# Shared expert's down projection in three f32r passes, laid behind its gate and up, with the skip weights loaded first

## The chip, the cores and the metric

The kernel runs on one core of one Trainium2 chip. The metric is the device time of one execution in microseconds; less is better. All inputs are in HBM in float32, and so is the output.

The core's engines have queues of their own, each in program order, and meet at semaphores: PE (TensorE, matmuls and transposes), DVE (VectorE), ACT (ScalarE), POOL (GpSimd) and SP (SyncE), which only issues transfers here.

## The reference

`x` is 8 x 128 x 256 (batch, channel, position). It goes through two gated branches. The first is a long convolution between products of context channels; the second is a mixture of 32 experts, 4 for a token, with 128 places for each, beside one shared expert with 704 hidden columns.

```
k = v = ctx_2048;  q = layernorm(x)
kv[b,i,j,h,:]  = k[b,h,i,:] * v[b,h,j,:]                    # 16 heads of 8 channels
out            = causal_conv(kv, ssm_kernel[h]) + kv * D[h]   # D: the skip weights
x = x + tanh(g_xattn) * sum_i out[b,i,j,h,:] * q[b,h,i,:]
z = rmsnorm(layernorm(x)) * w_norm                            # 1024 tokens of 256
routed = top 4 of 32 experts by softmax(z @ w_router), at most 128 tokens each,
         weight * (silu(z @ w_gate[e]) * (z @ w_up[e])) @ w_down[e]
shared = sigmoid(z @ w_shared_gate) * ((silu(z @ sw_gate) * (z @ sw_up)) @ sw_down)
x = x + tanh(g_ffn) * (layernorm(x) + routed + shared)
```

## The kernel before, in words

**First branch.** The convolution of a head is two matmuls of PE with a Toeplitz matrix `toep` (`unit`, L894 to L910). A unit is one head for four of the eight batch rows; there are 16 units for each of the two groups of rows, 32 in all. Its right side are the products `kv`, which `product` (L252) makes for four heads at a time in three instructions of 128x512. Before, DVE makes them for the first eight heads of group 0 and POOL makes all others (`pairs`, L286). The skip weights `D` are added to the diagonal of `toep`: ACT builds diagonal matrices `diag` from them (`diagonal`), and POOL adds these (`add_skip`, L280; pieces 0 and 1 are two heads each, then four heads each). DVE multiplies each unit's result by `q` (`unit_mul`, L604 and L606) and sums over `i` (`unit_sum`, L614), or for eight of the units POOL sums.

**Between the branches.** For each group of four rows: PE transposes the sums (`out_T`), DVE adds them to `x_sb` (`add_out`, L620) and takes statistics (`out_stats`, L626; `out_ask`, L632 to L635), ACT takes roots (`roots`, L420) and makes the normalised rows `z` (`rows`, L425), PE transposes them (`rows_T`, L931), ACT copies them to `xnT`, and PE makes the router's logits (`logits`, L940). DVE then chooses experts and ranks the tokens (`choose`, `place`, `slot_rows`). POOL scales the rows (`scale_rows`, L333), which go out to `z_scratch`, and fetches an expert's tokens by their row numbers (`gather`).

**The shared expert** works on 512 tokens at a time and on the 704 hidden columns in six chunks, five of 128 and one of 64, so chunks `v` = 0 to 5 are for the first half and 6 to 11 for the second (`CH` = 6). `sh_gu(v)` (L968) is gate and up in 12 f32r matmuls of 512 columns: the operands were split into a part `hi`, rounded to f32r, and the rest `lo`, and `PARTS` names the three passes hi*hi, hi*lo and lo*hi. ACT applies silu (`sh_silu`, L472), DVE multiplies by up into one of two buffers `sa` (`sh_mul`, L741), and `sh_dn(v)` (L991) is the down part in f32, for each of four token blocks one matmul of 256 columns, which runs as two instructions on PE. `sh_y` (L749) adds its sums to `x_sb`. Chunks 0 to 5 lie between the two branches' steps, chunks 6 to 11 behind the expert loop; in that tail DVE also adds the routed experts' rows (`add_rows`, L858, eight instructions each time). Before, the tail's order on PE is `sh_gu(6)`, `sh_gu(7)`, and then in turn `sh_dn(v)`, `sh_gu(v+2)`.

**The expert loop** between them (L1054 to L1087 on PE) has 32 steps.

The order on each engine is written out by hand in one function for each; there is no scheduler. Each buffer's reuse is guarded by a semaphore, for instance in `sh_mul`:

```
                if v >= 2:
                    dve.wait_ge(sdn_done, v - 1)
                V.tensor_tensor(sa[0:m, v % 2], sg[0:m, v % 2], B_UP[v % 2][0:m], ALU.mult).then_inc(sa_ready, 1)
```

## Time and profile before

| | before |
|---|---|
| median of 3 runs | 216.48 us (216.4 to 220.5) |
| the profiled execution | 217.74 us, its span 215.7 us |
| PE busy | 188.1 us (87%) |
| DVE busy | 130.9 us (61%) |
| POOL busy | 123.3 us (57%) |
| ACT busy | 81.2 us (38%) |
| mean granted clock of PE | 0.968 of full speed |
| PE down part (L1000), 96 instructions | 22.7 us |
| DMA | 42.59 MB, mean 197 GB/s |

The span is the time from the first to the last instruction of the profiled execution; that execution took 217.74 us as a whole, and it lies 1.26 us above the median. Shares of busy time are means over the whole span, and each stage has its own limit: one sees which from the busy tenths, and then from the timeline of that stage, where a row gives the start, the time, the engine, the line and, in brackets, how long the engine stood idle before it and who released it. Times of several instructions in one row (x4) are taken together. PE's rows overlap a little, since matmuls are pipelined.

### The profile page before, as it was taken

Reading aid. Unit: us, or ns where it says so; the run is one execution under the profiler, and the core shown is the slowest. Engines: PE = TensorE matmul, PEld = TensorE weight load, DVE = VectorE, ACT = ScalarE, POOL = GpSimd, SP = SyncE. Lnnn points to the kernel's source line nnn. Section 1 sums busy time; section 2 is a strip of 40 time slices with the busy share of each in tenths; the row PEclk is TensorE's granted clock in tenths of the full one; section 3 lists DMA queues with packets and bytes.
Section 4 is the critical chain, followed back from the end, with each engine's and each line's share of the span. In section 5 each row is a group of like instructions: output and inputs, shape, how many; then the busy total and the mean of one; then the engine's idle time right before and its main releaser. Section 6 shows DMA issues by size and latency. Waiting matters only on the chain.

```text
span 215.7 us, 3022 instructions
## 1 busy us (share of the span) xinstructions
PE 188.1 (87%) x900; PEld 143.0 (66%) x900; DVE 130.9 (61%) x352; ACT 81.2 (38%) x190; POOL 123.3 (57%) x140
## 2 busy tenths in 40 slices
PE   0098699883899699999999999999999998999991
PEld 0074366551577588878777777777777775888860
DVE  0889999999979897963425322232322233038885
ACT  2560158000482628520346444434444442811110
POOL 3289909999665608117777777777777543300000
PEclk9999759999699999999999999999999999999996
DMA  5899999500059982203359999998943211199602
GB/s 126 319 397 379 262 325 384 199 5 0 0 174 289 296 267 81 100 0 97 97 127 319 307 323 316 310 300 307 308 155 111 85 42 48 67 301 350 228 0 97
DMA packets 21263, 42.59 MB, mean 197 GB/s; under 512 B 3078, under 2 KB 14283, under 8 KB 21248
## 3 DMA queue, kind: packets, MB, share of 16 engines
q1 hardware_dynamic: 17600, 34.05, 48.3%
q0 software_dynamic: 3072, 8.08, 11.8%
q10 hardware_dynamic: 576, 0.27, 0.6%
q8 instruction: 7, 0.11, 0.2%
q14 instruction: 8, 0.07, 0.1%
HBM read 32.22 MB, written 10.49 MB: 198 GB/s over the span
## 4 chain that ended last, share of the span: by engine, by line
PE 70%; DVE 9%; POOL 9%; ACT 4%; issue 4%; DMA 3%; ACTq 0%; DVEq 0%; POOLq 0%
PE bank L1066 18%; PE bank L1087 13%; PE bank L987 11%; PE bank L1000 8%; POOL kv L257 7%; PE bank L909 6%; PE bank L1054 4%; PE bank L1078 3%; DMA skip_sb<-in_L_xattn_D 3%; PE bank L910 3%; POOL toep L284 2%; PE bank L940 2%; DVE x_sb L858 1%; DVE stats L626 1%; DVE prod L604 1%
## 5 line engine op out<-in xcount | busy, mean ns | idle before, releaser
L343 POOL DMA_INDIRECT y_scratch<-toep,row_to x32 | 32.3, 1009 | 16.9 <-ACT toep L490 10.4
L338 POOL DMA_INDIRECT toep<-z_scratch,row_of x32 | 31.9, 997 | 15.3 <-issue 7.9
L909 PE MATMUL bank<-kv,toep 128*128 128x384 f32 x64 | 30.9, 568 | 9.2 <-DVE prod L606 7.8
L756 DVE TENSOR_TENSOR act_u<-act_g,bank 128x176 f32<-128x176 f32 x32 | 10.8, 338 | 41.0 <-ACT act_g L484 41.0
L1066 PE MATMUL bank<-wgu,xeT 128*128 128x352 f32 x80 | 27.0, 460 | 0.0
L1000 PE MATMUL bank<-sdn,sa 128*128 128x256 f32 (+1 forms) x96 | 22.7, 381 | 0.0
L257 POOL TENSOR_TENSOR kv<-ctxT 128x512 f32<-128x512 f32 x18 | 22.6, 1284 | 0.1
L1087 PE MATMUL bank<-wdn,toep 88*128 88x256 f32 x80 | 20.8, 381 | 1.0 <-DVE toep L762 1.0
L762 DVE COPY toep<-bank 88x256 f32<-88x256 f32 x32 | 13.5, 421 | 13.4 <-PE bank L1078 13.4
L987 PE MATMUL bank<-xs_hi,sgu_hi 128*128 128x512 f32 (+1 forms) x48 | 20.4, 424 | 0.3 <-DVE prod L606 0.3
L909 PEld LDWEIGHTS bank<-kv,toep 128*128 128x128 f32 x64 | 11.7, 216 | 13.5 <-issue 10.2
L606 DVE TENSOR_TENSOR prod<-bank,qT 128x256 f32<-128x256 f32 x32 | 20.4, 638 | 0.0
L490 ACT ACTIVATE toep<-bank 128x256 f32<-128x256 f32 x32 | 12.3, 384 | 21.5 <-PE bank L1087 17.2
L910 PEld LDWEIGHTS bank<-kv,toep 128*128 128x128 f32 x64 | 13.6, 213 | 10.2 <-issue 3.0
L604 DVE TENSOR_TENSOR prod<-bank,qT 128x128 f32<-128x128 f32 x64 | 20.2, 397 | 0.1
L1000 PEld LDWEIGHTS bank<-sdn,sa 128*128 128x128 f32 (+1 forms) x96 | 17.8, 189 | 3.1 <-issue 0.3
L1087 PEld LDWEIGHTS bank<-wdn,toep 88*128 88x128 f32 x80 | 14.9, 189 | 6.5 <-DVE toep L762 1.5
L484 ACT ACTIVATE act_g<-bank 128x176 f32<-128x176 f32 x32 | 10.2, 318 | 23.7 <-PE bank L1066 23.5
L987 PE MATMUL bank<-xs_hi,sgu_lo 128*128 128x512 f32 (+1 forms) x48 | 18.8, 391 | 0.0
L987 PE MATMUL bank<-xs_lo,sgu_hi 128*128 128x512 f32 (+1 forms) x48 | 18.7, 390 | 0.0
L910 PE MATMUL bank<-kv,toep 128*128 128x192 f32 x64 | 17.4, 357 | 0.0
L1066 PEld LDWEIGHTS bank<-wgu,xeT 128*128 128x128 f32 x80 | 13.8, 193 | 4.2
(121 smaller groups left out, 326.8 us busy)
## 6 DMA issues: line engine op xcount, KB each, us to landing
wgu<-in_w_gate_up SPq DMA_DIRECT2D x10, 704.0 KB
kv<-in_w_gate_up SPq DMA_DIRECT2D x6, 704.0 KB
y_scratch<-zeros SPq DMA_DIRECT2D x1, 4096.0 KB, 25.7
...
```

The costliest lines, as they stand in the source:

```text
L257: eng.tensor_tensor(kv[:, (g * HC + hc) % KR, n * LO * LO:(n + 1) * LO * LO].rearrange("p (i j) n -> p i j n", i=LO), rows.unsqueeze(2).br ...
L338: nc.gpsimd.indirect_dma_start(xe[:, e % RX], None, z_dram, bass.IndirectOffsetOnAxis(ap=row_of[:, e:e + 1], axis=0)).then_inc(in_xe[e % R ...
L343: nc.gpsimd.indirect_dma_start(y_dram, bass.IndirectOffsetOnAxis(ap=row_to[:, e:e + 1], axis=0), ye[:, e % RY], None, bounds_check=TOPK * ...
L604: V.tensor_tensor(to[:, 0:LO, :, n * LO:(n + 1) * LO].rearrange("p j n i -> p j i n"), o[:, n * LO:(n + 1) * LO], q[:, n * LO:(n + 1) * LO ...
L606: V.tensor_tensor(to[:, LO:HD].rearrange("p j n i -> p j i n"), o[:, LO:].rearrange("p i j n -> p j i n"), q.unsqueeze(1).broadcast_to((P, ...
L762: V.tensor_copy(aT[:, e % 2].rearrange("p c t -> p (c t)"), bank[4 + e % 2][0:HALF, 0:2 * P]).then_inc(at_ready, 1)
L909: T.matmul(o, toep[:, h, 0:P], pairs, start=True, stop=False)
L910: T.matmul(o[:, :, QB:NC], toep[:, h, P:2 * P], pairs[:, :, 0:QB], start=False, stop=True).then_inc(unit_done, 1)
L987: last = T.matmul(to[v % 2][0:m], sgu[w][:, n, c, i * P:i * P + m], xs[a][:, c], start=(c == 0 and k == 0), stop=(c == 1 and k == 2))
L1000: last = T.matmul(B_ACC[j // 2][:, (j % 2) * D:(j % 2 + 1) * D], sa[0:m, v % 2, j * P:(j + 1) * P], sdn[0:m, i], start=(i == 0 and j % 2 = ...
L1066: last = T.matmul(bank[u][:, 0:2 * F].rearrange("p (n f) -> p n f", n=2), xeT[:, u, c], slot_gu(e // 2 % SLOTS)[:, u, :, c], start=(c == 0 ...
L1087: last = T.matmul(bank[7][:, 0:D], aT[:, e % 2, c], slot_dn(e // 2 % SLOTS)[:, e % 2, c], start=(c == 0), stop=(c == 1))
```

## The change

Six things change; the program is otherwise the same.

1. ACT's queue issues the transfer of the skip weights ahead of that of `x`.
2. The three products of heads 4 to 7 of group 0 go from DVE to POOL, which makes them ahead of its third `add_skip`. PE's waits follow.
3. The down weights `sdn` are split: ACT copies them to `sdn_hi` (128x1280 and 64x256), after PE's last `out_T`, and POOL makes `sdn_lo` by subtraction, between its work for group 0 and for group 1.
4. Each chunk of `sa` is split too: `sh_hi(v)` on ACT, then `sh_lo(v)` on DVE (128x512). The buffer `sa` comes free by `sar_ready` instead of `sdn_done`.
5. `sh_dn(v)` is 12 f32r matmuls of 256 columns instead of 4 in f32.
6. In the tail PE runs `sh_gu(v+2)` ahead of `sh_dn(v)`.

```diff
             add_skip(0)
             add_skip(1)
-            add_skip(2)
-            for hc in range(2, HC):
+            for hc in range(1, HC):
                 pairs(0, hc, (0, 1, 2))
                 add_skip(hc + 1)
...
             token_numbers(0)
+            for n in range(2):
+                pool.wait_ge(sdn_hi_ready, n + 1)
+                part = (slice(0, whole), slice(whole, CH))[n]
+                m = (P, FS - whole * P)[n]
+                nc.gpsimd.tensor_tensor(sdn_lo[0:m, part], sdn[0:m, part], sdn_hi[0:m, part].bitcast(F32),
+                                        ALU.subtract).then_inc(sdnr_ready, 1)
             scale_rows(1)
...
+            act.dma_start(skip_sb[:], skip).then_inc(in_skip, 16)
             act.dma_start(x_sb[:, GB:QB], x[:, GB:QB]).then_inc(in_x[1], 16)
-            act.dma_start(skip_sb[:], skip).then_inc(in_skip, 16)
...
+            def sh_hi(v):
+                m = rows_of(v % CH)
+                act.wait_ge(sa_ready, v + 1)
+                if v >= 2:
+                    act.wait_ge(sdn_done, v - 1)
+                A(sar[0][0:m, v % 2], sa[0:m, v % 2], ACT.Copy).then_inc(sa_hi_ready, 1)
...
             A(primed[:, 1:2], primed[:, 0:1], ACT.Sqrt)
+            act.wait_ge(unit_read, LAST)
+            sh_hi(0)
+            sh_hi(1)
+            act.wait_ge(oT_out, 4)
+            act.wait_ge(in_sdn, 32)
+            A(sdn_hi[:, 0:whole], sdn[:, 0:whole], ACT.Copy).then_inc(sdn_hi_ready, 1)
+            A(sdn_hi[0:FS - whole * P, whole], sdn[0:FS - whole * P, whole], ACT.Copy).then_inc(sdn_hi_ready, 1)
             roots(1)
...
                 if v >= 2:
-                    dve.wait_ge(sdn_done, v - 1)
+                    dve.wait_ge(sar_ready, v - 1)
...
+            def sh_lo(v):
+                m = rows_of(v % CH)
+                dve.wait_ge(sa_hi_ready, v + 1)
+                V.tensor_tensor(sar[1][0:m, v % 2], sa[0:m, v % 2], sar[0][0:m, v % 2].bitcast(F32),
+                                ALU.subtract).then_inc(sar_ready, 1)
...
             def sh_dn(v):
                 i, m = v % CH, rows_of(v % CH)
-                pe.wait_ge(sa_ready, v + 1)
+                pe.wait_ge(sar_ready, v + 1)
                 if v == 0:
                     pe.wait_ge(unit_read, LAST)
-                    pe.wait_ge(in_sdn, 32)
+                    pe.wait_ge(sdnr_ready, 2)
...
                 for j in range(QB):
-                    last = T.matmul(B_ACC[j // 2][:, (j % 2) * D:(j % 2 + 1) * D], sa[0:m, v % 2, j * P:(j + 1) * P], sdn[0:m, i],
-                                    start=(i == 0 and j % 2 == 0), stop=(i == CH - 1 and j % 2 == 1))
+                    for k, (w, a) in enumerate(PARTS):
+                        last = T.matmul(B_ACC[j // 2][:, (j % 2) * D:(j % 2 + 1) * D], sar[a][0:m, v % 2, j * P:(j + 1) * P],
+                                        sdnr[w][0:m, i], start=(i == 0 and j % 2 == 0 and k == 0),
+                                        stop=(i == CH - 1 and j % 2 == 1 and k == 2))
...
             for v in range(CH, 2 * CH):
-                sh_dn(v)
                 if v + 2 < 2 * CH:
                     sh_gu(v + 2)
+                sh_dn(v)
```

Where instructions stand on their engines is seen in three places. The first is DVE at the start of the first branch, before; L257 is `product` and L604 and L606 are the first unit's product:

```order
L767 TENSOR_SCALAR q_sb<-x_sb,rq,nbq 128x256 x2
L257 TENSOR_TENSOR kv<-ctxT 128x512 x2
L772 COPY qT<-bank 128x128x4
L257 TENSOR_TENSOR kv<-ctxT 128x512 x2
L604 TENSOR_TENSOR prod<-bank,qT 128x4x4x8 x2
L606 TENSOR_TENSOR prod<-bank,qT 128x4x8x8
```

The same place in the changed program, where these lines are L261, L634 and L636:

```order
L803 TENSOR_SCALAR q_sb<-x_sb,rq,nbq 128x256 x2
L261 TENSOR_TENSOR kv<-ctxT 128x512 x2
L808 COPY qT<-bank 128x128x4
L634 TENSOR_TENSOR prod<-bank,qT 128x4x4x8 x2
L636 TENSOR_TENSOR prod<-bank,qT 128x4x8x8
```

The two products between the copy of `qT` and the first unit are gone (the third stood behind the rows shown).

The second place is DVE between the branches, from `sh_mul(1)` to `out_ask(1)`, before:

```order
L741 TENSOR_TENSOR sa<-kv,bank 128x512
L620 SCALAR_TENSOR_TENSOR x_sb<-bank,tanh_g,x_sb 128x512
L626 BN_STATS stats<-x_sb 128x6 x2
L620 SCALAR_TENSOR_TENSOR x_sb<-bank,tanh_g,x_sb 128x512
L626 BN_STATS stats<-x_sb 128x6 x2
L632 BN_AGGR mv<-stats 128x2 x4
L634 TENSOR_SCALAR rv_in<-mv 128x4
L635 TENSOR_SCALAR rv_in<-mv 128x4
```

And in the changed program, where L776 is `sh_lo`:

```order
L771 TENSOR_TENSOR sa<-kv,bank 128x512
L650 SCALAR_TENSOR_TENSOR x_sb<-bank,tanh_g,x_sb 128x512
L656 BN_STATS stats<-x_sb 128x6 x2
L650 SCALAR_TENSOR_TENSOR x_sb<-bank,tanh_g,x_sb 128x512
L776 TENSOR_TENSOR sa_lo<-sa,sa_hi 128x512
L656 BN_STATS stats<-x_sb 128x6 x2
L662 BN_AGGR mv<-stats 128x2 x4
L664 TENSOR_SCALAR rv_in<-mv 128x4
L665 TENSOR_SCALAR rv_in<-mv 128x4
```

`sh_lo(0)` has come between `add_out(3)` and `out_stats(3)`. POOL's queue has at that place, in the changed program, `scale_rows(0)` and `token_numbers(0)`, then the two new subtractions (L382), and then `scale_rows(1)`:

```order
L337 TENSOR_TENSOR z<-z,wn_row 128x256 x4
L327 TENSOR_TENSOR hot<-onehot,tok_no 128x16x32
L382 TENSOR_TENSOR sdn_lo<-sdn,sdn_hi 128x1280
L382 TENSOR_TENSOR sdn_lo<-sdn,sdn_hi 64x256
L337 TENSOR_TENSOR z<-z,wn_row 128x256 x4
```

The new subtractions stand right behind the work for group 0, and nothing else of POOL was moved there.

The third place is the end of DVE's program, from `sh_mul(9)` on, before (L858 is `add_rows`, L749 `sh_y`):

```order
L741 TENSOR_TENSOR sa<-kv,bank 128x512
L858 SCALAR_TENSOR_TENSOR x_sb<-kv,w_tok,x_sb 128x256 x8
L741 TENSOR_TENSOR sa<-kv,bank 128x512
L858 SCALAR_TENSOR_TENSOR x_sb<-kv,w_tok,x_sb 128x256 x8
L741 TENSOR_TENSOR sa<-kv,bank 64x512
L858 SCALAR_TENSOR_TENSOR x_sb<-kv,w_tok,x_sb 128x256 x8
L749 SCALAR_TENSOR_TENSOR x_sb<-bank,w_sh,x_sb 128x256 x4
```

And in the changed program, where L895 is `add_rows` and L785 `sh_y`:

```order
L771 TENSOR_TENSOR sa<-kv,bank 128x512
L776 TENSOR_TENSOR sa_lo<-sa,sa_hi 128x512
L895 SCALAR_TENSOR_TENSOR x_sb<-kv,w_tok,x_sb 128x256 x8
L771 TENSOR_TENSOR sa<-kv,bank 128x512
L776 TENSOR_TENSOR sa_lo<-sa,sa_hi 128x512
L895 SCALAR_TENSOR_TENSOR x_sb<-kv,w_tok,x_sb 128x256 x8
L771 TENSOR_TENSOR sa<-kv,bank 64x512
L776 TENSOR_TENSOR sa_lo<-sa,sa_hi 128x512
L895 SCALAR_TENSOR_TENSOR x_sb<-kv,w_tok,x_sb 128x256 x8
L776 TENSOR_TENSOR sa_lo<-sa,sa_hi 64x512
L785 SCALAR_TENSOR_TENSOR x_sb<-bank,w_sh,x_sb 128x256 x4
```

Each set of eight additions has an `sh_lo` ahead of it, and the last `sh_lo` stands behind the last eight.

## Rows read from the trace of the kernel before

**Rows 1.** The page, busy tenths in 40 slices of 5.4 us, by engine.

```profile
PE   0098699883899699999999999999999998999991
...
DVE  0889999999979897963425322232322233038885
...
PEclk9999759999699999999999999999999999999996
```

**Rows 2.** Timeline, 6 to 22 us: start, us, engine, line, operation, count [idle <-releaser].

```profile
6.91 1.28 ACT L400 ACTIVATE kv<-ident,skip_sb 128x128 f32<-128x128 f32 x4 [2.78 <-DMA skip_sb<-in_L_xattn_D]
...
10.19 1.28 DVE L257 TENSOR_TENSOR kv<-ctxT 128x512 f32<-128x512 f32 x2
...
11.41 1.27 POOL L284 TENSOR_TENSOR toep<-toep,kv 128x512 f32<-128x512 f32 x1 [1.61 <-ACT kv L400]
...
13.00 3.07 DVE L257 TENSOR_TENSOR kv<-ctxT 128x512 f32<-128x512 f32 x2
...
13.43 0.85 PE L910 MATMUL bank<-kv,toep 128*128 128x192 f32 x2
...
15.99 0.61 DVE L604 TENSOR_TENSOR prod<-bank,qT 128x128 f32<-128x128 f32 x2
...
16.92 0.77 DVE L257 TENSOR_TENSOR kv<-ctxT 128x512 f32<-128x512 f32 x1
...
18.79 3.61 POOL L257 TENSOR_TENSOR kv<-ctxT 128x512 f32<-128x512 f32 x3
```

**Rows 3.** Timeline, 50 to 53.5 us, POOL and DVE.

```profile
50.75 3.31 POOL L296 TENSOR_TENSOR sgu_lo<-wgu,sgu_hi 128x704 fp32r<-128x704 f32 x2
...
51.36 1.08 DVE L634 TENSOR_SCALAR rv_in<-mv 128x4 f32<-128x4 f32 x1
```

**Rows 4.** Timeline, 74 to 82 us, DVE and PE.

```profile
74.43 0.68 DVE L741 TENSOR_TENSOR sa<-kv,bank 128x512 f32<-128x512 f32 x1
...
77.48 0.75 DVE L626 BATCH_NORM_STATS2 stats<-x_sb 128x6 f32<-128x256 f32 x2
...
78.69 0.17 DVE L634 TENSOR_SCALAR rv_in<-mv 128x4 f32<-128x4 f32 x1
...
81.77 0.74 PE L931 MATMUL bank<-ident,z 128*128 128x128 f32 x4 [0.16 <-ACT z L425]
```

**Rows 5.** Timeline of ACT, copies from f32 to f32r.

```profile
33.95 2.55 ACT L509 ACTIVATE sgu_hi<-wgu 128x2816 fp32r<-128x2816 f32 x1
...
60.53 1.06 ACT L445 ACTIVATE xs_hi<-xnT 128x1024 fp32r<-128x1024 f32 x1
```

**Rows 6.** Chain that ended last: start us, us, what.

```profile
84.25 1.71 PE bank L940 x16
...
189.77 1.73 PE bank L1000 x8
191.50 2.73 PE bank L987 x12
```

**Rows 7.** Timeline of DVE, 194 to 213 us.

```profile
194.33 0.69 DVE L741 TENSOR_TENSOR sa<-kv,bank 128x512 f32<-128x512 f32 x1 [3.42 <-PE bank L987]
194.93 3.25 DVE L858 SCALAR_TENSOR_TENSOR x_sb<-kv,w_tok,x_sb 128x256 f32<-128x256 f32 x8
...
207.73 0.68 DVE L741 TENSOR_TENSOR sa<-kv,bank 64x512 f32<-64x512 f32 x1 [0.63 <-issue]
...
211.62 1.66 DVE L749 SCALAR_TENSOR_TENSOR x_sb<-bank,w_sh,x_sb 128x256 f32<-128x256 f32 x4
```

**Rows 8.** Stretches: busy us and count by engine, granted clock, DMA share, GB/s.

```profile
53.00:56.00 3.00, 1.36 (x5) 0.86 (x6) 2.93 (x12) 1.66 (x4) 1.27 (x2) 0.88 0.00 0
56.00:58.00 2.00, 2.00 (x5) 1.30 (x6) 2.00 (x8) 0.42 (x1) 1.84 (x4) 0.50 0.00 0
```

**Rows 9.** Timeline, 98 to 103 us, DVE and PE.

```profile
98.77 0.68 DVE L741 TENSOR_TENSOR sa<-kv,bank 64x512 f32<-64x512 f32 x1 [1.13 <-PE bank L1000]
...
102.78 1.35 PE L1066 MATMUL bank<-wgu,xeT 128*128 128x352 f32 x4
```

More of the change, by code:

```diff
@@ L38, in build @@
     CH = -(-FS // P)
+    whole = FS // P
     rows_of = lambda i: min(P, FS - i * P)
@@ L109, in build @@
         xeT = sb("xeT", [P, 2, 2, P])
+        sar = [sb(n, [P, 2, QT], F32R) for n in ("sa_hi", "sa_lo")]
+        sdn_hi = sb("sdn_hi", [P, CH, D], F32R)
+        sdn_lo = sb("sdn_lo", [P, CH, D], F32R)
+        sdnr = (sdn_hi, sdn_lo)
         sgu_raw = wgu[:].rearrange("p r n c f -> p (r n c f)")[:, 0:4 * FS].rearrange("p (n c f) -> p n c f", n=2, c=2)
@@ L163, in build @@
             "xs_hi_ready xs_ready gate_done up_done ssilu_done sa_ready sdn_done sy_read")
-        added, acc_done, log_copied, rank_copied, onehot_ready, paired = sems(
-            "added acc_done log_copied rank_copied onehot_ready paired")
+        added, acc_done, log_copied, rank_copied, onehot_ready, paired, sa_hi_ready, sar_ready, sdn_hi_ready, sdnr_ready = sems(
+            "added acc_done log_copied rank_copied onehot_ready paired sa_hi_ready sar_ready sdn_hi_ready sdnr_ready")
         B_OUT = B_XT = (bank[7], bank[3])
@@ L206, in _ @@
             sp.dma_start(sgu_raw[:, 1].rearrange("p c f -> p (c f)"), sw_up.rearrange("(p c) f -> p (c f)", c=2)).then_inc(in_shared, 16)
-            whole = FS // P
             sp.dma_start(sdn[:, 0:whole], sw_down[0:whole * P].rearrange("(i p) d -> p i d", p=P)).then_inc(in_sdn, 16)
@@ L530, in _ @@
             logits_out(1)
+            sh_hi(2)
             sh_silu(3)
@@ L534, in _ @@
             A(half_tanh[:], arg[:, :, E], ACT.Tanh, scale=0.5).then_inc(half_ready, 1)
+            sh_hi(3)
+            sh_silu(4)
             base(1)
-            sh_silu(4)
+            sh_hi(4)
             sh_silu(5)
+            sh_hi(5)
             ex_xT(0)
@@ L549, in _ @@
             exps()
-            for v in range(CH, 2 * CH):
+            sh_silu(CH)
+            for v in range(CH + 1, 2 * CH):
                 sh_silu(v)
+                sh_hi(v - 1)
+            sh_hi(2 * CH - 1)
         @block.vector
@@ L783, in _ @@
             transposed_out()
-            dve.wait_ge(in_ctx[1], 16)
-            product(V, 0, 1, 0, kv0_ready)
-            product(V, 0, 1, 1, kv0_ready)
             for v in range(LAST):
@@ L792, in _ @@
                 if g == 0:
-                    if n == 0:
-                        product(V, 0, 1, 2, kv0_ready)
                     if n == 3:
@@ L825, in _ @@
             add_out(3)
+            sh_lo(0)
             out_stats(3)
@@ L828, in _ @@
             norms(1)
+            sh_lo(1)
             place(0)
@@ L831, in _ @@
             choose(1)
+            sh_lo(2)
             sh_mul(3)
             place(1)
+            sh_lo(3)
+            sh_mul(4)
             slot_rows()
@@ L836, in _ @@
             shared_gate()
-            sh_mul(4)
+            sh_lo(4)
             sh_mul(5)
+            sh_lo(5)
             sh_y(0)
@@ L864, in _ @@
             sh_mul(CH + 1)
+            sh_lo(CH)
             sh_mul(CH + 2)
+            sh_lo(CH + 1)
             dve.wait_ge(sy_read, QB)
@@ L868, in _ @@
             sh_mul(CH + 3)
+            sh_lo(CH + 2)
             add_rows(2)
             sh_mul(CH + 4)
+            sh_lo(CH + 3)
             add_rows(4)
             sh_mul(CH + 5)
+            sh_lo(CH + 4)
             add_rows(6)
+            sh_lo(CH + 5)
             dve.wait_ge(added, count[0])
@@ L900, in unit @@
                     pe.wait_ge(skip_added, hc + 2)
-                if g == 0 and hc < 2:
-                    pe.wait_ge(kv0_ready, 3 * (hc + 1))
+                if g == 0 and hc == 0:
+                    pe.wait_ge(kv0_ready, 3)
                 else:
-                    pe.wait_ge(kv_ready, 3 * (g * HC + hc - 1))
+                    pe.wait_ge(kv_ready, 3 * (g * HC + hc))
                 if v >= 4:
```

## The prediction

> **What bounds the kernel now.** I read the page first: the busy tenths in 40 slices of 5.4 us [rows 1]. TensorE (PE) has most of the nines, but between about 11 and 60 us they are on DVE, and the granted clock falls there. So the span has parts with different owners, and I then read each part in the order of time.
>
> From 16 to 45 us DVE is the bound: its first unit product starts at 15.99 [rows 2], and its slices stay at nine [rows 1]. From 74 to 82 us the chain is a row of short steps: DVE adds the branch output and takes statistics, ACT takes roots and scales rows `z`, PE transposes them at 81.77 after having stood idle for them [rows 4]. PE has nothing left to do there, so a later `z` is a later everything. From 104 to 184 us PE is at nines with the experts [rows 1]; nothing in the change touches that loop, so it is moved as a block. From 184 to 207 us PE is again full, alternating 12 matmuls of gate and up (L987, one every 0.228 us) with 8 instructions of the down part (L1000), which take 1.73 us per chunk [rows 6]. Behind it DVE does one `sh_mul` and eight row additions per chunk, and after PE's last gate and up the end belongs to DVE: product at 207.73, eight additions, four `sh_y` [rows 7].
>
> **1. The start: three products go from DVE to POOL, and skip weights come first.** In the trace ACT begins its diagonals at 6.91, when the skip weights land, and the root for DVE's scales stands behind these 1.28 us, although its input was ready early in them [rows 2]. With the skip weights ahead of `x` in ACT's queue the diagonals are done before, and the root, the scales and PE's transposes come about 0.7 us earlier. Half of the first four `x` rows is issued a little later in exchange; the statistics of the other half cover that. On DVE two products took 3.07 us from 13.00 (uncontended they take 1.28 for two, at 10.19), and the third 0.77 at 16.92. With these gone, DVE's first unit product waits for PE's first unit, which ended at 13.43 + 0.85 = 14.3 and would end at about 13.6. DVE's second, 0.93 (15.99 to 16.92) and some latency behind that, starts at about 14.7, where it started at the third product's end, 17.6: 2.9 us earlier, and since DVE is then the bound, that is kept until the end of the units. What could take it back is POOL, which has the three products now, 1.2 us each (3.61 for three at 18.79) [rows 2]. But POOL idled 1.61 us before 11.41 and fills that now: if the second piece of `ctxT` has landed by 10.0, twelve products and three `add_skip` of 1.27 end at about 10.0 + 14.4 + 3.8 = 28.3. Unit 16, the first that needs the last of them, comes on DVE behind sixteen products of 0.93 at least, after 28.9. So -2.9, with bounds -2.2 (only the removed 0.77 and the wait for PE's first unit, 14.3 + 0.1 against 15.99) and -3.6 (all 3.84 less 0.2).
>
> **2. The middle: a lock between POOL and DVE.** The trace shows that a POOL operation that reads SBUF holds DVE off. At 50.75 POOL ran two subtractions of 128x704 in 3.31 us, and DVE's `rv_in` (4 elements) took 1.08 us from 51.36, ending at 52.44, when the first of them ended; the same instruction took 0.17 at 78.69, when POOL was idle [rows 3, 4]. The two DVE products at 13.00 with 3.07 instead of 1.28 are the same, with two SBUF inputs on DVE [rows 2].
>
> Now the order. On ACT `sh_hi(0)` and `sh_hi(1)` come first; the latter waits for the product that DVE ends at 74.43 + 0.68 = 75.1 [rows 4]. ACT copies of 2816 and 1024 columns took 2.55 and 1.06 us [rows 5], so 0.83 ns a column and 0.2 fixed: 0.63 for 512 columns, 1.27 for 1280. `sdn_hi` thus ends at about 75.2 + 0.55 + 1.27 = 77.05, and POOL, idle by then, begins `sdn_lo` at about 77.15. At 0.00236 us a column (1.67 for 704) its 1280 columns hold it until 80.15. DVE issues `sh_lo(0)`, two SBUF inputs, right behind `add_out(3)`, at about 77.4: 0.25 us too late. It waits until 80.15 and runs 0.6; `out_stats(3)`, which stood at 77.48, comes at 80.8. That is +3.3 for all of DVE, for `z` on ACT and for PE's transposes (81.77). Were DVE first in the race, POOL would run from 78.0 to 81.0, and `rv_in` would wait for it instead: 81.05 against 78.69, +2.4. PE has no cover: its last matmuls of `sh_gu(3)` go out before 81, and it would idle for some 3 us.
>
> The Trainium skill ("SBUF — State Buffer", Who interferes with whom) says that whichever of the two engines issues first has the pair for its whole instruction. By that alone either order costs; the trace agrees, by the 1.08 us above.
>
> **3. The clock behind that hole.** From 53 to 56 us PE was busy 1.36 of 3 us, and from 56 to 58 the granted clock was 0.50, the lower level (1.2 GHz) [rows 8]. A hole of 3 us before the transposes at 85 should do the same. The first `sh_dn` and part of the logits, some 1.4 us of work on the path, would then take twice as long. Bounds 0 and +1.8; I take +1.1.
>
> **4. Cost of one down chunk.** Now 8 f32 instructions, 1.73 us, against 2.73 us for the 12 f32r matmuls of 512 columns of gate and up [rows 6]. Then 12 f32r matmuls of 256 columns, a form the trace does not have. Lower bound: half of the 512 columns' streaming at the full clock (512 / 2.4 GHz = 0.213), 0.107 each, 1.28 us. Upper bound: the 512-column pace itself, 2.73 / 12 = 0.228. The weight load should not be what binds: 16 f32 matmuls of 33 columns with a load each took 1.71 us at 84.25 [rows 6], 0.107 each, so a load of 128 columns goes at 0.11 behind a matmul. With that and the 0.015 us that the 512-column form has over its streaming I take 0.12, so 1.45 us: 0.28 saved per chunk.
>
> The Trainium skill ("TensorE: Matmul & The Clock Gate", What overlaps and what doesn't) states that a weight load overlaps matmuls in flight only where the row groups differ. Here they are the same, so by it load and matmul would add up, about 0.21 us each by the page's P/1.2 ns, an estimate of 2.6 us per chunk. The 512-column row speaks against it: 0.228 leaves no room for a load behind 0.213 of streaming.
>
> From 82 to 102 us six down chunks lie on PE. DVE's and ACT's steps between logits and `slot_rows` set most of that stretch, so their saving is hidden up to the first gather near 96, and `sh_lo(2)` costs 0.3 there. Behind it the last three shrink, and `sh_mul(5)` no longer waits for a down chunk (it stood at 98.77, behind `sh_dn(3)`): `sh_dn(5)` can start at 99.6, behind `sh_lo(5)`, and ends at 101.1, where with its 1.73 it now ends at about 102.2. So the first expert matmul, at 102.78, comes about 1.0 earlier [rows 9]. Bounds -0.2 (the gather lands no earlier than now) and -1.4.
>
> **5. The tail.** The new order runs `sh_gu(v+2)` before `sh_dn(v)`: only three down chunks lie before the last gate and up. PE, which starts this part at about 184.2, could end it at 184.2 + 6 x 2.73 + 3 x 1.45 = 204.9, against 184.2 + 6 x 2.73 + 4 x 1.73 = 207.5. But DVE now has per chunk 0.60 (`sh_mul`) + 0.60 (`sh_lo`) + 3.25 (eight additions) [rows 7] = 4.45 us, and PE only 4.18. DVE starts the first set of additions at 193.8 (they stood at 194.93) and ends the fourth at 210.4 (before, at 211.6). Only then come `sh_lo(11)`, 0.7, and PE's `sh_dn(11)`, whose half must end before `sh_y` can start: 211.1 + 0.7 + 0.3 = 212.1, against 211.62. So +0.5. `sh_lo(11)` queued behind eight additions is the wait that takes the place of PE's work. Bounds: -0.3 with 0.107 per matmul; +1.5 if PE, idle 2.4 us before `sh_dn(11)`, gets it at the lower clock.
>
> **Sum.** -2.9 + 3.3 + 1.1 - 1.0 + 0.5 = +1.0 us. It is made against a profiled execution of 217.74 us (span 215.7); the median of the three runs is 216.48, 1.26 lower, and the change is added to that: 217.5 us.
>
> **The rivals.**
> - *No stall in the middle* (20%). POOL's `sdn_lo` or DVE's `sh_lo(0)` runs clear of the other, or a subtraction does not hold DVE off for its whole length. For it: the race is over 0.25 us, and the two mechanisms differ (a tensor_scalar of 4 elements waited, a subtraction of 512 has not been seen to wait for 3 us). Against it: [rows 2, 3]. Terms 2 and 3 fall away: -3.4 us, 213.1; with the better ends of terms 1, 4 and 5, -5.3, 211.2.
> - *The f32r matmuls cost what 512 columns cost*, 0.228 (6%). PE then takes 5.46 us per chunk in the tail, `sh_dn(11)` ends near 217 instead of 213 (+5 for term 5), and the chunks from 88 to 102 us add about 4 in place of -1.0: +10.5, some 227 us. It begins to count at 0.143 us per matmul, where PE's chunk passes DVE's 4.45, and in proportion it passes the 2% line near 0.16. For it: no row shows this width. Against it: a load of 0.107 fits below the streaming, so nothing seen so far needs more. This is the slower side.
> - *The stall and a late start* (7%). POOL, with three more products, makes DVE wait for units 4 to 7 or for unit 16 (its margin above was 0.6 us), and term 1 is lost: +3.9, 220.4, over the 2% line with a cold tail (+4.9, 221.4).
> - *The forecast*: 67%.
>
> **Chances.** 2% of the time, 4.3 us, is about what a measurement of this kernel can tell from no change: below 212.1 is faster, above 220.8 slower. Faster: nearly half of the first rival, 0.09. Slower: all of the second, half of the third, and 0.02 for ends of terms that add up: 0.12. The rest, 0.79, is within 2%. The range from 213.0 to 220.6 leaves out most of the faster half of the first rival and the slower cases, some 0.2.
>
> **What would show it.** Step 1: the DVE unit products start near 14 and 14.7. Step 2: `sa_lo` near 75 us (in after's time, 2.9 earlier than here) takes about 3 us, or `rv_in` does; POOL's `sdn_lo` row of 3 us lies over it. Step 3: a clock of 0.5 after it. Step 4: the down chunks at 1.45 us. Step 5: DVE without gaps from the first additions, PE with them. The forecast is wrong if `sa_lo` takes 0.7 everywhere, or if a down chunk is above 1.9 us.

## The result, and the profile after

The changed kernel takes 223.87 us (median of 4 runs, 222.5 to 225.31), before 217.2 us (4 runs, 216.4 to 220.5) beside it: ratio 1.0291, interval 1.0247 to 1.0335. That is slower, and above the range of 213.0 to 220.6. (All ratios here leave out executions in a slower state that the chip shows at times, so they differ a little from the quotient of two medians.)

The profiled execution has a span of 222.3 us against 215.7, so 6.6 us are to be found. I read the start of the same instruction in both timelines, in order of time:

| starts at, us | before | after | difference | grown since the line above |
|---|---|---|---|---|
| DVE's second unit product | 17.61 | 20.21 | +2.60 | +2.60 |
| `add_out(2)` on DVE | 75.26 | 79.42 | +4.16 | +1.56 |
| `z` of group 1 on ACT | 79.64 | 85.83 | +6.19 | +2.03 |
| first gather on POOL | 96.01 | 101.61 | +5.60 | -0.59 |
| first expert matmul on PE | 102.78 | 107.50 | +4.72 | -0.88 |
| first gate and up of the tail | 183.96 | 190.23 | +6.27 | +1.55 |
| end | 215.7 | 222.3 | +6.6 | +0.33 |

The page's tenths after, against [rows 1]:

```profile
PE   0049769894699698999999998999999999999953
...
DVE  1695999999979789997434332322322322079993
...
POOL 3599926999683736625777777777777534300000
PEclk9999979999669969999999999999999999999996
```

PE starts later (004 for 009), and DVE is at nines to the end.

**The start** ([rows 2] before), timeline of ACT's queue, DVE and POOL:

```profile
0.73 0.41 ACTq L401 DMA_DIRECT2D skip_sb<-in_L_xattn_D  x1
1.17 0.46 ACTq L402 DMA_DIRECT2D x_sb<-in_x  x1
4.43 0.75 DVE L600 BATCH_NORM_STATS2 stats<-x_sb 128x6 f32<-128x256 f32 x2 [3.56 <-DMA x_sb<-in_x]
4.67 1.28 ACT L409 ACTIVATE kv<-ident,skip_sb 128x128 f32<-128x128 f32 x4 [0.55 <-DMA skip_sb<-in_L_xattn_D]
7.33 0.75 DVE L600 BATCH_NORM_STATS2 stats<-x_sb 128x6 f32<-128x256 f32 x2 [2.15 <-DMA x_sb<-in_x]
9.94 3.69 POOL L261 TENSOR_TENSOR kv<-ctxT 128x512 f32<-128x512 f32 x3
10.03 2.53 DVE L803 TENSOR_SCALAR q_sb<-x_sb,rq,nbq 128x256 f32<-128x256 f32 x2
12.48 3.37 DVE L261 TENSOR_TENSOR kv<-ctxT 128x512 f32<-128x512 f32 x2
18.29 0.63 DVE L634 TENSOR_TENSOR prod<-bank,qT 128x128 f32<-128x128 f32 x2 [1.84 <-PE bank L953]
20.21 0.62 DVE L634 TENSOR_TENSOR prod<-bank,qT 128x128 f32<-128x128 f32 x2 [0.83 <-PE bank L953]
```

The diagonals did move, from 6.91 to 4.67. But the half of `x` issued 0.44 us later landed at 7.3: DVE idled 2.15 us for it, and its statistics ended at 8.1 instead of 6.4. Then POOL's three products, now at 9.94, lay over DVE's normalisation (2.53 for 1.27) and over its next two products (3.37 for 1.28).

**Between the branches** ([rows 4] before), timeline of DVE and POOL:

```profile
80.88 0.73 DVE L650 SCALAR_TENSOR_TENSOR x_sb<-bank,tanh_g,x_sb 128x512 f32<-128x512 f32 x1
81.53 0.68 DVE L776 TENSOR_TENSOR sa_lo<-sa,sa_hi 128x512 fp32r<-128x512 f32 x1
81.62 4.09 POOL L382 TENSOR_TENSOR sdn_lo<-sdn,sdn_hi 128x1280 fp32r<-128x1280 f32 x2 [5.01 <-ACT sdn_hi L546]
82.13 0.75 DVE L656 BATCH_NORM_STATS2 stats<-x_sb 128x6 f32<-128x256 f32 x2
83.33 1.72 DVE L664 TENSOR_SCALAR rv_in<-mv 128x4 f32<-128x4 f32 x1
```

DVE won the race by 0.09 us, and `rv_in`, 0.17 in [rows 4], took 1.72. POOL's first piece is 3.39 of the 4.09.

**The clock** ([rows 8] before), stretches of PE alone (us, busy and count, granted clock, DMA share, GB/s):

```profile
60.00:62.00 2.00, 2.00 (x10) 0.50 0.00 0
...
76.00:78.00 2.00, 0.01 (x1) 1.00 0.90 308
78.00:80.00 2.00, 1.73 (x9) 0.56 1.03 277
80.00:82.00 2.00, 2.00 (x8) 0.58 0.84 273
82.00:84.00 2.00, 2.00 (x11) 1.00 0.72 276
```

Before, the same view has

```profile
60.00:62.00 2.00, 1.78 (x16) 1.00 0.24 44
```

So two things differ. The known stretch at the lower level lasts until 64 us (6.8 us in all), where before it was over at 59 (3.4 us). And there is a second one, from 78 to 82, behind a hole of PE. It takes in PE's transposes of the sums (`out_T`), on which `add_out(2)` waits. Behind the lock, from 82 us on, the clock is full. The table's +1.56 at `add_out(2)` is only in part the second stretch. Some 1.0 of it is there before the transposes start: DVE waits longer for ACT's silu, and so for PE's gate and up, ahead of `sh_mul(0)`, before and after:

```profile
71.72 0.69 DVE L741 TENSOR_TENSOR sa<-kv,bank 128x512 f32<-128x512 f32 x1 [0.48 <-ACT kv L472]
```

```profile
75.44 0.69 DVE L771 TENSOR_TENSOR sa<-kv,bank 128x512 f32<-128x512 f32 x1 [1.28 <-ACT kv L481]
```

From the start of the transposes to `add_out(2)` it is then 1.15 us for 0.69, with the eight of them at 1.97 for 1.09. That 0.46 is the second stretch's direct share.

**The tail** ([rows 7] before), the same view of DVE, and PE's last down chunk in the chain:

```profile
212.56 0.68 DVE L776 TENSOR_TENSOR sa_lo<-sa,sa_hi 128x512 fp32r<-128x512 f32 x1
213.16 3.25 DVE L895 SCALAR_TENSOR_TENSOR x_sb<-kv,w_tok,x_sb 128x256 f32<-128x256 f32 x8
216.32 0.68 DVE L776 TENSOR_TENSOR sa_lo<-sa,sa_hi 64x512 fp32r<-64x512 f32 x1
218.14 1.87 DVE L785 SCALAR_TENSOR_TENSOR x_sb<-bank,w_sh,x_sb 128x256 f32<-128x256 f32 x4 [1.14 <-PE bank L1044]
```

```profile
198.76 1.43 PE bank L1044 x12
...
217.06 2.06 PE bank L1044 x12
```

A down chunk is 1.43 us for 12 f32r matmuls, 0.12 each, and the last `sh_lo` stands on the path.

### The profile page after: what moved, and what is told of

The parts are those of the page before. It is cut to its first block, busy times and chain, and to the rows that moved or that the text cites. A ratio compares the mean times of both kernels' runs of the same rounds, so it can differ in the third digit from the quotient of the medians.

```text
span 222.3 us, 3158 instructions
## 1 busy us (share of the span) xinstructions
PE 188.1 (85%) x948; PEld 145.0 (65%) x948; DVE 139.6 (63%) x361; ACT 89.1 (40%) x204; POOL 132.1 (59%) x145
## 4 chain that ended last, share of the span: by engine, by line
PE 56%; DVE 24%; DMA 6%; issue 5%; POOL 5%; ACT 3%; DVEq 0%; ACTq 0%; POOLq 0%
PE bank L1111 15%; PE bank L1132 12%; PE bank L1030 8%; PE bank L952 5%; PE bank L1044 4%; DVE x_sb L895 4%; DMA y_scratch<-toep,row_to 3%; POOL kv L261 3%; PE bank L1099 3%; DVE prod L634 3%; PE bank L1123 3%; DMA x_sb<-in_x 3%; DVE prod L636 3%; DVE oT L644 2%; PE bank L953 2%
## 5 line engine op out<-in xcount | busy, mean ns | idle before, releaser
L347 POOL DMA_INDIRECT y_scratch<-toep,row_to x32 | 33.2, 1037 | 17.2 <-ACT toep L506 11.4
L342 POOL DMA_INDIRECT toep<-z_scratch,row_of x32 | 31.3, 979 | 14.6 <-issue 5.5
L261 POOL TENSOR_TENSOR kv<-ctxT 128x512 f32<-128x512 f32 x21 | 25.9, 1260 | 0.1
L506 ACT ACTIVATE toep<-bank 128x256 f32<-128x256 f32 x32 | 12.3, 384 | 27.7 <-PE bank L1132 14.2
L634 DVE TENSOR_TENSOR prod<-bank,qT 128x128 f32<-128x128 f32 x64 | 19.8, 389 | 2.7 <-PE bank L953 2.7
L952 PEld LDWEIGHTS bank<-kv,toep 128*128 128x128 f32 x64 | 11.9, 215 | 14.1 <-issue 10.9
L953 PEld LDWEIGHTS bank<-kv,toep 128*128 128x128 f32 x64 | 13.9, 217 | 10.5 <-issue 3.6
L636 DVE TENSOR_TENSOR prod<-bank,qT 128x256 f32<-128x256 f32 x32 | 20.2, 630 | 0.0
L1030 PE MATMUL bank<-xs_hi,sgu_hi 128*128 128x512 f32 (+1 forms) x48 | 19.9, 414 | 0.0
L1044 PE MATMUL bank<-sdn_hi,sa_hi 128*128 128x256 f32 (+1 forms) x48 | 14.1, 294 | 2.6 <-DVE sa_lo L776 2.6
L1111 PE MATMUL bank<-kv,xeT 128*128 128x352 f32 x48 | 16.2, 460 | 0.0
```

Source lines behind the costliest of these rows:

```text
L261: eng.tensor_tensor(kv[:, (g * HC + hc) % KR, n * LO * LO:(n + 1) * LO * LO].rearrange("p (i j) n -> p i j n", i=LO), rows.unsqueeze(2).br ...
L342: nc.gpsimd.indirect_dma_start(xe[:, e % RX], None, z_dram, bass.IndirectOffsetOnAxis(ap=row_of[:, e:e + 1], axis=0)).then_inc(in_xe[e % R ...
L347: nc.gpsimd.indirect_dma_start(y_dram, bass.IndirectOffsetOnAxis(ap=row_to[:, e:e + 1], axis=0), ye[:, e % RY], None, bounds_check=TOPK * ...
L634: V.tensor_tensor(to[:, 0:LO, :, n * LO:(n + 1) * LO].rearrange("p j n i -> p j i n"), o[:, n * LO:(n + 1) * LO], q[:, n * LO:(n + 1) * LO ...
L636: V.tensor_tensor(to[:, LO:HD].rearrange("p j n i -> p j i n"), o[:, LO:].rearrange("p i j n -> p j i n"), q.unsqueeze(1).broadcast_to((P, ...
L952: T.matmul(o, toep[:, h, 0:P], pairs, start=True, stop=False)
```

## The experiments

Twelve kernels ran. Ratios are to the kernel before, run beside them (medians 217.9 to 218.0 us); "the changed kernel" is the one above, 1.0291.

**The start, one half at a time.** The theory from the trace (A1 in the expectations) is that the skip weights' 8 KB ahead of `x` cost more than they give; the rival (A2) is that POOL's products do it.

```diff
# e4_skip_first_alone: the kernel before, with
+            act.dma_start(skip_sb[:], skip).then_inc(in_skip, 16)
             act.dma_start(x_sb[:, GB:QB], x[:, GB:QB]).then_inc(in_x[1], 16)
-            act.dma_start(skip_sb[:], skip).then_inc(in_skip, 16)
# e2_x_first: the changed kernel, with the same two lines turned back
# e3_products_back: the changed kernel, with
             add_skip(0)
             add_skip(1)
-            for hc in range(1, HC):
+            add_skip(2)
+            for hc in range(2, HC):
# ... and the three product(V, 0, 1, ...) back on DVE
# e1_front_as_before: the changed kernel, with both
# e9_prod_moved_alone: the kernel before, with the products on POOL
```

> The kernel before with only the skip weights issued ahead of x. Theory A1: half of x lands about 1.9 us later, all of the start shifts by 1.5 to 2 us, and the kernel is slower by that: ratio 1.007 to 1.010. The opposite (as the prediction had it): the diagonals and the root come earlier, and the time is 0.5 to 0.7 us less.

> The changed kernel with only the order of ACT's two transfers undone: x ahead of the skip weights; POOL keeps the three products. Theory A1 (the late half of x, landed at 7.3 instead of 5.4, is what delays DVE's first steps): x lands near 5.4 again, the second unit's product starts about 1.9 us earlier, at 18.3, and the time falls by 2 us or more, to 221.5 or so. Theory A2 (POOL's products, which hold DVE's scaling and its own products off from 10 to 15.8, are the cost): less than 0.7 us changes.

> The changed kernel with only the three products back on DVE; the skip weights stay first. Theory A1 (the late x): x still lands at 7.3 and the second unit's product stays within 0.7 us of 20.2, the time near 223. Theory A2 (POOL's products and the lock): DVE's scaling of x goes back from 2.5 to 1.3 us, the second unit's product comes before 19.5, and the time falls by more than 1 us.

> The changed kernel with its start as before: x is issued ahead of the skip weights, and DVE makes the three products of heads 4 to 7 again. Theory A (the start lost 2.6 us at the second unit's product, 20.21 against 17.61, and 3.7 by 78 us with a longer stretch at the low clock): the second unit's product is back at 17.6, and the time is 3.5 to 4 us below the changed kernel, 219.5 to 220.5. Theory B (the middle and the tail carry the loss, what the start loses is caught up behind other waits): less than 1 us below it, 223 or more.

> The kernel before with one edit: the three products of heads 4 to 7 go from DVE to POOL, ahead of add_skip(2). Theory A (the move gives nothing: DVE's second unit product then waits for PE's second unit, which waits for POOL's products, 3.7 us for three, and these hold DVE's normalisation and its own products off): the second unit product starts at 17.3 to 18 us (17.61 before) and the time is -0.3 to +0.8 us. Theory B (my first step for the products alone: DVE is free 3.8 us earlier): it starts at 14.7 to 15.5 and the time is 1.5 to 2.5 us below before.

| | ratio, interval | second unit product at |
|---|---|---|
| before | 1 | 17.61 |
| products moved alone (e9) | 0.9972, 0.9935 to 1.0009 | 17.69 |
| skip weights first alone (e4) | 1.0070, 1.0024 to 1.0115 | 18.85 |
| changed kernel | 1.0291, 1.0247 to 1.0335 | 20.21 |
| changed, `x` first (e2) | 1.0145, 1.0079 to 1.0211 | 17.75 |
| changed, products back (e3) | 1.0251, 1.0207 to 1.0295 | 18.79 |
| changed, both (e1) | 1.0179, 1.0117 to 1.0241 | 16.51 |

The order of the two transfers alone makes the kernel slower, by 1.2 us at the second product and 0.7% in the time. In its timeline DVE waits for `x` as after:

```profile
4.46 0.75 DVE L570 BATCH_NORM_STATS2 stats<-x_sb 128x6 f32<-128x256 f32 x2 [3.60 <-DMA x_sb<-in_x]
7.54 0.75 DVE L570 BATCH_NORM_STATS2 stats<-x_sb 128x6 f32<-128x256 f32 x2 [2.32 <-DMA x_sb<-in_x]
```

The products moved alone give nothing. The timeline of e9, whose profiled execution took 222.08 us against its median of 217.96 and is read here for its first 20 us only, shows why:

```profile
10.11 3.37 DVE L257 TENSOR_TENSOR kv<-ctxT 128x512 f32<-128x512 f32 x2
...
15.93 0.63 DVE L603 TENSOR_TENSOR prod<-bank,qT 128x128 f32<-128x128 f32 x2 [1.84 <-PE bank L904]
...
17.69 0.63 DVE L603 TENSOR_TENSOR prod<-bank,qT 128x128 f32<-128x128 f32 x2 [0.67 <-PE bank L904]
```

DVE's remaining two products take 3.37 for 1.28 beside POOL's, and it then waits for PE, 1.84 and 0.67 us. Both halves together cost more at the second product (2.60) than their sum (1.24 + 0.08): once `x` is late, POOL's products fall on the normalisation too. The runs with e1's code up to there put the second product at 16.51, 17.39, 17.45 and 17.52 us (e1, e8, e13, e14), so a difference below 1 us in one profile of this place says little. Against what was expected: e2 fits A1 (2.6 us faster than the changed kernel), and e9 fits its theory A. e3 fits neither theory whole. The second product came 1.42 us earlier, more than A1 allowed, and the time fell by 0.7 us, less than A2 asked; so both halves cost something, and e3's 18.79 is e4's 18.85. e1 missed as well: it is 2.0 us faster than the changed kernel, between A's 3.5 to 4 and B's less than 1. With the whole start turned back, 1.8% (1.2 to 2.4) is left: half of the loss or more lies elsewhere.

**The lock.**

```diff
# e5_split_lo: the changed kernel, with
-            for n in range(2):
+            for n in range(CH):
...
-                nc.gpsimd.tensor_tensor(sdn_lo[0:m, part], ...
+                nc.gpsimd.tensor_tensor(sdn_lo[0:m, n], ...
```

> The changed kernel with one edit: POOL makes sdn_lo in six pieces of 256 columns (0.6 us each) instead of one of 1280 and one of 256 columns. Theory A (the lock: a POOL subtraction holds DVE off for its whole length): rv_in is held 0.6 us at most instead of 1.72, sh_lo(0) still runs 0.7; POOL and DVE take turns, so z on ACT comes 0.8 to 1.3 us earlier than in the changed kernel (85.83), and the time is 222.3 to 223.0, ratio to before about 1.023. Theory B (POOL's work in SBUF costs DVE in proportion to its total length, however it is cut): z stays near 85.8 and the time at 223.9. Theory C (not the lock but the cold clock makes the loss there): also no change.

It took 222.26 us, 1.0201 (1.0142 to 1.0259). Timeline of POOL and DVE:

```profile
80.72 0.68 DVE L775 TENSOR_TENSOR sa_lo<-sa,sa_hi 128x512 fp32r<-128x512 f32 x1
80.81 4.68 POOL L381 TENSOR_TENSOR sdn_lo<-sdn,sdn_hi 128x256 fp32r<-128x256 f32 x6 [4.99 <-ACT sdn_hi L545]
82.51 0.21 DVE L663 TENSOR_SCALAR rv_in<-mv 128x4 f32<-128x4 f32 x1
```

`rv_in` takes 0.21 for 1.72, although POOL works longer in all (4.68 for 4.09). From `add_out(2)` to `z` it is 4.89 us, against 6.41 after and 4.38 before. So at `z` theory A holds: the hold ends with the piece. The time doesn't confirm it. The interval overlaps that of the changed kernel, and the gain at `z` is nearly gone at the first gather, which comes 22.00 us behind `add_out(2)`, after 22.19: PE has gate and up to do until 85.5 and takes up the transposes of `z` only then. The 1.6 us by which this profile is shorter lie almost wholly elsewhere, 0.9 ahead of `add_out(0)` and 0.6 in the expert loop.

The cleaner test of the pieces is in the profile of e8 (below), where POOL came first, by 0.33 us:

```profile
77.00 4.64 POOL L382 TENSOR_TENSOR sdn_lo<-sdn,sdn_hi 128x256 fp32r<-128x256 f32 x6 [3.40 <-ACT sdn_hi L546]
77.33 0.96 DVE L776 TENSOR_TENSOR sa_lo<-sa,sa_hi 128x512 fp32r<-128x512 f32 x1
```

`sh_lo(0)` takes 0.96 us there. With the long subtraction ahead of it by as much, in e6 below, it takes 3.18.

**The tail.**

```diff
# e6_tail_lo: the changed kernel, with
-            add_rows(6)
             sh_lo(CH + 5)
+            add_rows(6)
# e7_tail_order_alone: the kernel before, f32, with
             for v in range(CH, 2 * CH):
-                sh_dn(v)
                 if v + 2 < 2 * CH:
                     sh_gu(v + 2)
+                sh_dn(v)
```

> The changed kernel with one edit: sh_lo(11) stands ahead of the last eight additions instead of behind them. Theory A (in the tail DVE is the bound and its last sh_lo, PE's last down chunk behind it and the wait for it, 1.14 us idle before sh_y at 218.14, are what the new order costs): sh_y starts 0.9 us earlier counted from the first gate and up of the tail and runs 0.2 shorter, since the down sums are there; time 0.9 to 1.1 us below the changed kernel. Theory B (the tail is set by PE, which has to make 25 us of work in it): no change, since PE's last down chunk is not the last work.

> The kernel before with one edit: in the tail PE runs gate and up of chunk v+2 ahead of the f32 down part of chunk v. Theory A (before, PE is without gaps in the tail, 6 x 2.73 + 6 x 1.73 = 26.8 us, and with two buffers sa the product of chunk v+2 waits for the down part of chunk v in either order): no change, -0.3 to +0.3 us. Theory B (only three down chunks stand before the last gate and up, so DVE's last product and additions come a down chunk earlier): -1.2 to -1.7 us. If A holds, the new order alone gives nothing, and what it can give depends on sa coming free at sh_lo.

e6 took 223.47 us, 1.0231 (1.0175 to 1.0288). From the first gate and up of the tail to the end it has 31.26 us, against 32.07 after and 31.74 before. `sh_y` now follows the additions without a wait:

```profile
213.59 0.68 DVE L776 TENSOR_TENSOR sa_lo<-sa,sa_hi 64x512 fp32r<-64x512 f32 x1 [0.24 <-ACT sa_hi L488]
214.20 3.24 DVE L895 SCALAR_TENSOR_TENSOR x_sb<-kv,w_tok,x_sb 128x256 f32<-128x256 f32 x8
217.48 1.66 DVE L785 SCALAR_TENSOR_TENSOR x_sb<-bank,w_sh,x_sb 128x256 f32<-128x256 f32 x4
```

That is 0.8 us in the profile, where A said 0.9 to 1.1. The time fell by 0.4 us only, and the intervals of the two kernels overlap. All profiles together are clearer: the tail has 31.74 to 31.80 us in three with an f32 tail (before, e4 and e7), 31.98 to 32.96 in the seven with the tail of the changed kernel, and 31.19 to 31.26 in the three with this edit (e6, e8 and e14). So term 5 was +0.2 to +1.2, and the edit turns it into -0.5. The same profile showed the other outcome of the race in the middle, without an edit there. POOL was first, by 0.32 us:

```profile
80.03 4.09 POOL L382 TENSOR_TENSOR sdn_lo<-sdn,sdn_hi 128x1280 fp32r<-128x1280 f32 x2 [3.39 <-ACT sdn_hi L546]
80.35 3.18 DVE L776 TENSOR_TENSOR sa_lo<-sa,sa_hi 128x512 fp32r<-128x512 f32 x1
```

`sh_lo(0)` took 3.18 us, and from `add_out(2)` to `z` it is 7.34 us, 2.96 over before; e2 and e3, where POOL was first too, have 7.35 and 7.33, and e1, where DVE was first, has 6.40. The outcome goes with the clock: DVE was first in the three profiles with the second low stretch (after, e1, e5) and POOL in the four without (e2, e3, e6, e8). With POOL first PE runs dry behind the lock, and e6 and e3 then have a low stretch of 3.4 us there, as step 3 said; e2 has none. In e6:

```profile
84.00:86.00 2.00, 0.11 (x1) 1.00 0.48 138
86.00:88.00 2.00, 1.27 (x6) 0.57 0.02 8
```

From `z` to the first expert matmul e6 and e3 have 22.51 and 22.65 us, e2 has 21.68: that stretch costs 0.8 to 1.0.

e7 took 218.0 us, 0.9991 (0.9957 to 1.0024): the order alone is worth nothing in f32, which fits that with two buffers `sa` the product of chunk v+2 waits for down chunk v in either order (tail 31.80 against 31.74).

**The expert loop.** Its code is not touched, yet it grew by 1.55 us. The theory is that POOL paces it.

```diff
# e12_tail_only: e1_front_as_before, with chunks 0 to 5 in f32 as before, and on POOL
             for e in range(RX):
                 gather(e)
+            for n in range(CH):
+                pool.wait_ge(sdn_hi_ready, 1 if n < whole else 2)
+                m = P if n < whole else FS - whole * P
+                nc.gpsimd.tensor_tensor(sdn_lo[0:m, n], sdn[0:m, n], ...
# e13_lo_last: the same, these lines behind the last scatter instead
# e14_lo_last_tail: e13 with the edit of e6
```

> The first of these variants (x first, products on DVE) with the f32r passes only for chunks 6 to 11: chunks 0 to 5 are in f32 as before, no sh_hi or sh_lo for them, and POOL makes sdn_lo in six pieces behind its first eight gathers. Theory A (what is left over of the loss, +4 us, lies in the middle: the lock, the cold clock behind it, and an expert loop that starts about 0.9 us nearer to its gathers but is paced by POOL's gathers and scatters and gives that back): z on ACT is back near 79.7, the first expert matmul 6.8 us behind the first gather, the loop as before, and the time is that of before plus the tail's +0.3 to +0.8, so a ratio of 1.001 to 1.005. Theory B (the three passes cost where they stand, in the tail above all, for instance through DVE's and ACT's extra reads and writes): the ratio stays above 1.01.

> The variant with f32r only for chunks 6 to 11, with one edit: POOL makes sdn_lo in its six pieces behind its last scatter instead of behind its first eight gathers. Theory A (POOL paces the expert loop: there every us of POOL work moves the tail by a us; the pieces took 3.7 us there and the stretch from the first gather to the first gate and up of the tail grew from 87.95 to 92.47): that stretch is back at 87.9 to 88.3 and the time 3.3 to 4.3 us below the 221.5 of that variant, ratio to before 0.998 to 1.004. Theory B (PE paces the loop, and the longer stretch was chance or DMA): the time stays above 220.5.

> As the variant before, and with sh_lo(11) ahead of the last eight additions. If both readings hold (POOL work off the loop costs nothing; the tail's new order is worth 0.8 us once its last sh_lo is moved), this takes all of the change that gives something and leaves out what costs: 0.3 to 0.8 us below before, ratio 0.996 to 0.999. If the tail's f32r gives nothing on the chip even so, it is 1.000 to 1.004.

e12 took 221.51 us, 1.0146 (1.0098 to 1.0194). That is the ratio of its theory B, but the trace fits neither of its two theories. Its front is that of before or better (`z` at 78.88, first expert matmul at 102.02), its middle 4.38 us without a stall, and all of its loss is in the loop: from the first gather to the tail's first gate and up it has 92.47 us, before 87.95. The only thing added there is POOL's subtractions, ahead of its ninth gather, which comes 5.26 us behind the eighth, where before it comes 1.26 behind. e13, with them 80 us later, has 87.92 and took 218.39 us, 1.0017 (0.9982 to 1.0051), as its theory A said. So at this place 4.14 us of POOL work cost 4.52 us. POOL has no reserve there. The timeline of POOL in the kernel before, in the steady part:

```profile
142.00 1.02 POOL L343 DMA_INDIRECT y_scratch<-toep,row_to  x1 [0.31 <-issue]
143.33 0.98 POOL L338 DMA_INDIRECT toep<-z_scratch,row_of  x1 [0.30 <-issue]
144.61 1.02 POOL L343 DMA_INDIRECT y_scratch<-toep,row_to  x1 [0.30 <-issue]
```

and of PE:

```profile
140.95 1.35 PE L1066 MATMUL bank<-wgu,xeT 128*128 128x352 f32 x4
...
143.46 1.35 PE L1066 MATMUL bank<-wgu,xeT 128*128 128x352 f32 x4
```

One scatter and one gather are 2.61 us on POOL, with 0.30 idle behind each. PE's round is 2.51, and in the kernel before it is 2.50 to 2.53 in all steps but the first and the last. So before, PE paces the loop and POOL doesn't yet; but POOL's rounds are 0.10 longer, and its start times count from the first gather, so its lead over PE shrinks with each.

In the kernel before and in e4, e7, e8 and e13, first gather to tail is 87.89 to 87.95 us. The first expert matmul comes 6.77 us behind the first gather where chunks 0 to 5 are in f32 (e13), and 5.9 where they are in f32r (e8). So the nearly 0.9 us that f32r wins ahead of the loop is lost in it whole. The profile of e8 shows where. ACT copies an expert's result into one of four buffers, which comes free when the scatter of four experts earlier has landed, and PE's next down part waits for that copy (L506 is the copy):

```profile
142.10 0.38 ACT L506 ACTIVATE toep<-bank 128x256 f32<-128x256 f32 x1 [1.92 <-DMA y_scratch<-toep,row_to]
142.63 1.10 PE L1137 MATMUL bank<-wdn,toep 88*128 88x256 f32 x4 [0.25 <-ACT toep L506]
```

So what PE meets, once it runs earlier, is POOL's scatter and its landing, 5.9 to 6.5 us behind the issue in e8's chain. Which of the two one would have to shorten was not tried. The other profiles have 88.0 to 89.6, the changed kernel 88.62, with the same wait of ACT (2.29 us at 137.13 in the changed kernel); why it is longer in some was not tried either.

e14 took 217.3 us, 0.9989 (0.9957 to 1.0020), tail 31.23 us.

**All of it together.**

```diff
# e8_front_split_tail: e1_front_as_before, with the edits of e5 and e6
```

> All twelve chunks in f32r, with x first, products on DVE, sdn_lo in six pieces at its place, and sh_lo(11) ahead of the last additions. By the sum of the parts measured alone (front -2 us, pieces -1.5, last sh_lo -0.8, from 223.9): 219.6 us, ratio 1.007 to 1.010; what is left above before is sh_lo(0), the cold stretch behind it and the expert loop's start that POOL gives back. If the parts don't add up: 221 or more.

It took 218.41 us, 1.0050 (1.0017 to 1.0083), 1.2 us better than the sum of the single gains that was expected. So these three repairs take back 2.4 of the 2.9%. Neither it nor e14 beats the kernel before.

## Why the prediction was wrong

**Step 1 failed, by sign.** It said that half of `x` is issued a little later and that "the statistics of the other half cover that". They take 0.75 us, and the late half landed 2.9 us behind the start of the first ones. The edit that moved the transfers costs 1.2 us at the second product, in place of the 0.7 gained. It also said that POOL "fills" its idle time; it did, over DVE's instructions. Term 2 used the lock between the two, and [rows 2] already showed it (3.07 for 1.28), but term 1 counted only DVE's three removed products and not what POOL's new ones hold. Its rival "a late start" was put at 7% and as a gain lost at most, so the range had no room for +2.6 in place of -2.9. This is 5.5 us at the second product; the gap between forecast (+1.0) and span (+6.6) is 5.6, and the other deviations nearly cancel. (By its own numbers the smaller bound of the term was -2.4 and not -2.2, which changes nothing.) In the time, turning the start back gives 2.0 us (e1) to 2.6 us (e2, the transfers alone) of the 6.3 lost: with the start turned back the kernel is still 1.4 to 1.8% slower.

**Step 2 was right**, in mechanism and nearly in size: it gave +3.3 with POOL first and +2.4 with DVE first; the runs have +2.96 and +2.03. The sum took POOL first, and in the profile of the changed kernel DVE was. The Trainium skill ("SBUF — State Buffer", Who interferes with whom) lets the first of the two keep the pair for its whole instruction, and the 3.18 us of `sh_lo(0)` behind one long subtraction, against 0.96 behind a short one (e8), agree. The rival without a stall fell.

**Step 3 hung on who was first.** In the changed kernel PE had no hole behind the lock that lowered its clock: its transposes of the sums had come late too, so gate and up reached to 86.3 us. Where POOL was first with its long subtraction, the low stretch came in two of three profiles (e3, e6, not e2) and cost 0.8 to 1.0 us (forecast +1.1). What stands at its place in the table, +1.56, lay ahead of the lock. The change isn't needed for that: e13 and e14 have the same program up to there and differ at its very end, and PE's transposes are, in e13,

```profile
73.62 1.09 PE L960 MATMUL bank<-ident,oT 128*128 128x128 f32 x8 [1.46 <-DVE oT L637]
```

and in e14

```profile
75.40 1.97 PE L960 MATMUL bank<-ident,oT 128*128 128x128 f32 x8 [2.26 <-DVE oT L637]
```

From `add_out(0)` to `add_out(2)` they take 28.69 and 30.84 us. Of the 2.15 between them 1.69 is there when the transposes start, and 0.46 comes with the second stretch. What differs ahead of it is the first low stretch, 6.8 us long in both, which begins 4 us behind `add_out(0)` in e13 and 9 in e14. The other profiles fall into that order: 28.79 where it begins at 4.5 us (e12), 29.55 to 29.65 at 6.5 to 7, 30.15 at 8.5 (e7, without a second stretch), and 30.74 to 31.02 at 8.5 to 9 with a second stretch (after, e1, e5); the kernel before, with a first stretch of half the length, has 29.46. So the +1.56 goes with where the two low stretches fall, and that may be chance; whether the change makes late ones more frequent is open.

**Step 4 was right up to its last sentence.** A matmul of 256 columns goes at 0.12 us and a chunk at 1.43 (forecast 1.45); the rival at 0.228 fell. The rule of the Trainium skill ("TensorE: Matmul & The Clock Gate", What overlaps and what doesn't), by which the estimate was 2.6 us per chunk, doesn't hold for these f32r matmuls. From `z` to the first expert matmul the gain is 1.47 us (forecast 1.0). Part of that is `z`'s delay being caught up: where `z` came less late the gain is 0.70 (e8) and 0.14 (e5). The list of six changes leaves out that DVE's `sh_mul(4)` now stands ahead of `slot_rows` and ACT's `base(1)` behind `sh_silu(4)`; e12 and e13 have this with the f32 chunks and need 23.14 us as before, so it gives nothing here. But "the first expert matmul comes earlier" was taken as "all behind it comes earlier", and the lead is given back in the loop, with more (+1.55, of which 0.88 is the lead), a term that the prediction put at nothing because PE stood at nines. The row of POOL, seven tenths, hid rounds of 2.61 us, 0.10 longer than PE's.

**Step 5 was right:** +0.33 in the profile (+0.2 to +1.2 over the seven with this tail), forecast +0.5, with the very wait that was named.

By stage the forecast gives -2.9, +3.3, +1.1, -1.0, +0.5, and the trace +2.6, +2.0, +1.6 (another place, perhaps chance), -1.5 and then +1.55 in the loop, +0.3. That the middle terms come near to the forecast's is in part luck, since the second low stretch that cost something ahead of the lock goes with the cheaper outcome of the race in it.
